# One scatter target for all experts, with gathers, matmuls and scatters in units of 128 rows

## The diff under test

`odd_sum`, the store that set it to zero, and the last DMA are gone: every expert's rows are added to `out`. The unit of work is 128 rows instead of 256, from the gather to the scatter. GpSimd issues seven gathers, then two scatters and up to two gathers in turn, so that nine gathers stand between the scatters. A pair of scatters waits until all earlier pairs have landed. On TensorE the order for unit u is: the products with W1 and W3 of u, the transpose of u + 1, the product with W2 of u - 1. Of ScalarE, TensorE and VectorE the diff below shows the new side alone; the old one stands in the listing above.

```diff
--- before.py
+++ after.py
@@ -250,8 +250,8 @@
         wlog = sb("wlog", [P, 2 * E])
         nm8 = sb("nm8", [P, E])
         rs8 = sb("rs8", [P, E])
-        act1 = [probs_all[:, 8 + 2 * i:10 + 2 * i, :] for i in range(2)]
-        hT = [probs_all[:, 12 + 2 * i:14 + 2 * i, :] for i in range(2)]
+        act1 = [probs_all[:, 8 + 2 * i, :].rearrange("p (t n) -> p t n", t=2) for i in range(2)]
+        hT = [probs_all[:, 12 + 2 * i, :].rearrange("p (t n) -> p t n", t=2) for i in range(2)]
         ysc = [zT_all[:, i, :].rearrange("p (i c) -> p i c", i=2) for i in range(2)]
         def dram(name, shape, dt):
@@ -262,8 +262,6 @@
-        odd_sum = dram("odd_sum", (B * S, D), F32)
@@ -325,12 +323,11 @@
-        gathered = [sem(f"gathered{i}") for i in range(E)]
+        gathered = [sem(f"gathered{i}") for i in range(E + 1)]
-        scattered = [sem(f"scattered{i}") for i in range(2)]
-        merged = sem("merged")
+        scattered = sem("scattered")
@@ -376,7 +373,9 @@
-        AHEAD_E = E
+        UNITS = 2 * E
+        AHEAD = 7
@@ -498,8 +497,6 @@
                     sp.wait_ge(kv_psum, SLOTS)
                     sp.dma_start(w1n[:, :, :], a["L1_ffn_W1"].rearrange("e (t p) c -> p (e t) c", p=P)).then_inc(ld_moe, 16)
                     sp.dma_start(w3n[:, :, :], a["L1_ffn_W3"].rearrange("e (t p) c -> p (e t) c", p=P)).then_inc(ld_moe, 16)
-                    sp.dma_start(odd_sum.rearrange("(p r) (h d) -> p (r h) d", p=P, h=2),
-                                 wg_pad[:, 0:64].unsqueeze(1).to_broadcast([P, 32, 64])).then_inc(rows_out, 16)
                     sp.dma_start(w2n[:, :, :], a["L1_ffn_W2"].rearrange("e c h -> c e h")).then_inc(ld_moe, 16)
             sp.wait_ge(z_ready[NMOE], B)
@@ -511,10 +508,8 @@
             sp.wait_ge(ids_stored, 16)
             sp.dma_start(ids[:, :].rearrange("p (e i) -> p e i", i=2), idscr.rearrange("e (p i) -> p e i", i=2)
                          ).then_inc(ids_ready, 16)
-            sp.wait_ge(rows_out, 48)
-            sp.wait_ge(scattered[0], 16 * E)
-            sp.wait_ge(scattered[1], 16 * E)
-            sp.wait_ge(merged, 16)
+            sp.wait_ge(rows_out, 32)
+            sp.wait_ge(scattered, 16 * UNITS)
         @block.gpsimd
         def _(pool):
@@ -690,39 +685,35 @@
                 if step == AT["constants_moe"]:
                     constants_moe()
-            def gather(e):
-                for k in (2 * e, 2 * e + 1):
-                    pool.indirect_dma_start(out=xg[:, k, :], out_offset=None, in_=zrows[:, :],
-                                            in_offset=bass.IndirectOffsetOnAxis(ap=ids[:, k:k + 1], axis=0)
-                                            ).then_inc(gathered[e], 16)
-
-            def scatter(e):
-                pool.wait_ge(y_ready, e + 1)
-
-                wait(pool, scattered[e % 2], 32 * (e // 2))
-                for i in range(2):
-                    k = 2 * e + i
-                    pool.indirect_dma_start(out=(out.rearrange("b s d -> (b s) d"), odd_sum)[e % 2],
-                                            out_offset=bass.IndirectOffsetOnAxis(ap=ids[:, k:k + 1], axis=0),
-                                            in_=ysc[e % 2][:, i, :], in_offset=None, compute_op=ALU.add,
-                                            ).then_inc(scattered[e % 2], 16)
+            def gather(u):
+                pool.indirect_dma_start(out=xg[:, u, :], out_offset=None, in_=zrows[:, :],
+                                        in_offset=bass.IndirectOffsetOnAxis(ap=ids[:, u:u + 1], axis=0)
+                                        ).then_inc(gathered[u if u < 2 else u // 2 + 1], 16)
+
+            def scatter(u):
+                pool.wait_ge(y_ready, u + 1)
+
+                wait(pool, scattered, 32 * (u // 2))
+                pool.indirect_dma_start(out=out.rearrange("b s d -> (b s) d"),
+                                        out_offset=bass.IndirectOffsetOnAxis(ap=ids[:, u:u + 1], axis=0),
+                                        in_=ysc[u // 2 % 2][:, u % 2, :], in_offset=None, compute_op=ALU.add,
+                                        ).then_inc(scattered, 16)
             pool.wait_ge(hot_low_ready, 1)
             tt(place[:, 1, 0:E * TP, :].rearrange("p (c e) k -> p c (e k)", e=E),
                hot_low[:, 0:E * TP, :].rearrange("p (c e) k -> p c (e k)", e=E),
                tilec[:, 0:TP].unsqueeze(2).to_broadcast([P, TP, E * 16]), ALU.mult).then_inc(hot_tiles, 1)
-            pool.wait_ge(rows_out, 48)
+            pool.wait_ge(rows_out, 32)
             pool.wait_ge(ids_ready, 16)
-            for e in range(AHEAD_E):
-                gather(e)
+            for u in range(AHEAD):
+                gather(u)
             for e in range(E):
-                scatter(e)
-                if e + AHEAD_E < E:
-                    gather(e + AHEAD_E)
-            pool.wait_ge(scattered[0], 16 * E)
-            pool.wait_ge(scattered[1], 16 * E)
-            pool.dma_start(out.rearrange("b (r s) d -> (b r) (s d)", r=16), odd_sum.rearrange("(a s) d -> a (s d)", a=128),
-                           accum_op=ALU.add, max_dma_last_dim=8192).then_inc(merged, 16)
+                scatter(2 * e)
+                scatter(2 * e + 1)
+
+                for u in (AHEAD + 2 * e, AHEAD + 2 * e + 1):
+                    if u < UNITS:
+                        gather(u)
         @block.scalar
         def _(act):
@@ -931,25 +922,23 @@
...
             act.wait_ge(hot_low_ready, 1)
             act.activation(place[:, 0, :, :], hot_low, ACT.Copy, scale=tokp[:, 0:1]).then_inc(hot_tiles, 1)
+            def turned_in(u):
+                act.wait_ge(xgT_psum, u + 1)
+                copy(xgT[:, u, :], lane_ps[u % 2][:, 0:P]).then_inc(xgT_ready, 1)
+
+            def gated(u):
+                act.wait_ge(up_psum, u + 1)
+                if u >= 2:
+                    act.wait_ge(hT_ready, u - 1)
+                act.activation(act1[u % 2], score_ps[u % 2][:, 0:S], ACT.Tanh, scale=0.5).then_inc(tanh1_done, 1)
+                act.wait_ge(ws_added, u + 1)
+                act.activation(wslot[:, u:u + 1], wlog[:, u:u + 1], ACT.Exp).then_inc(wslot_ready, 1)
             turned_in(0)
+            for u in range(UNITS):
+                if u + 1 < UNITS:
+                    turned_in(u + 1)
+                gated(u)
         @block.tensor
         def _(pe):
@@ -1283,51 +1272,46 @@
...
                              place[:, :, n, :], start=(c == 0), stop=(c == NT - 1))
             ins.then_inc(id_psum, 1)
+            def down(u):
+                pe.wait_ge(hT_ready, u + 1)
+                if u >= 2:
+                    pe.wait_ge(y_ready, u - 1)
+                for t in range(2):
+                    ins = mm(quad_ps[u % 2][:, 0:P], hT[u % 2][:, t, :], w2T[:, 2 * (u // 2) + t, :],
+                             start=(t == 0), stop=(t == 1))
                 ins.then_inc(down_psum, 1)
             pe.wait_ge(moe_wT, len(turn_moe))
+            def turn_in(u):
+                if u < 2:
+                    pe.wait_ge(gathered[u], 16)
+                else:
+                    pe.wait_ge(gathered[u // 2 + 1], 32)
+                if u >= 2:
+                    pe.wait_ge(ws_added, u - 1)
+                tr(lane_ps[u % 2][:, 0:P], xg[:, u, :], ident[:, :]).then_inc(xgT_psum, 1)
+
+            def up(u):
+                e = u // 2
+                pe.wait_ge(xgT_ready, u + 1)
+                mm(lane_ps[u % 2][:, S:S + 1], xgT[:, u, :], wg_pad[:, 120 + e:121 + e],
+                   start=True, stop=True).then_inc(ws_psum, 1)
+                if u >= 2:
+                    pe.wait_ge(hT_ready, u - 1)
+                for t in range(2):
+                    mm(score_ps[u % 2][:, P * t:P * t + P], w1T[:, 2 * e + t, :], xgT[:, u, :], start=True, stop=True)
+                    ins = mm(st_ps[u % 2][:, P * t:P * t + P], w3T[:, 2 * e + t, :], xgT[:, u, :], start=True, stop=True)
+                ins.then_inc(up_psum, 1)
             turn_in(0)
+            for u in range(UNITS):
+                up(u)
+                if u + 1 < UNITS:
+                    turn_in(u + 1)
+                if u >= 1:
+                    down(u - 1)
+            down(UNITS - 1)
         @block.vector
         def _(dve):
@@ -1658,30 +1642,30 @@
...
             pair = idpair[:, :].rearrange("p (e v k) -> p e v k", v=2, k=16)
             stt(idrows[:, :, :], pair[:, :, 1, :], float(P), pair[:, :, 0, :], ALU.mult, ALU.add).then_inc(idrows_ready, 1)
+            def weigh(u):
+                e = u // 2
+                dve.wait_ge(down_psum, u + 1)
+                dve.wait_ge(wslot_ready, u + 1)
                 if e >= 2:
+
+                    dve.wait_ge(scattered, 32 * (e - 1))
+                ts(ysc[e % 2][:, u % 2, :], quad_ps[u % 2][:, 0:P], wslot[:, u:u + 1], rs8[:, e:e + 1],
+                   ALU.mult, ALU.mult).then_inc(y_ready, 1)
+
+            for u in range(UNITS):
+                dve.wait_ge(ws_psum, u + 1)
```

(38 more changed lines are left out.)

## The computation

```python
def _L1_ffn_ref(x, Wg, W1, W2, W3):            # x (8, 256, 128): 2048 tokens; 8 experts, hidden 256
    b, t, c = x.shape
    e = Wg.shape[0]
    n = b * t
    capacity = max(1, int(CAPACITY_FACTOR * n / e))      # 256
    x_flat = x.reshape(n, c)
    scores = (x_flat @ Wg.T).T
    top_vals, token_idx = jax.lax.top_k(scores, capacity)
    token_w = jax.nn.softmax(top_vals, axis=-1)
    xg = x_flat[token_idx]
    h = jax.nn.silu(jnp.einsum('eic,ehc->eih', xg, W1)) * jnp.einsum('eic,ehc->eih', xg, W3)
    y = jnp.einsum('eih,ech->eic', h, W2) * token_w[..., None]
    out = jnp.zeros_like(x_flat).at[token_idx.reshape(-1)].add(y.reshape(-1, c))
    return out.reshape(b, t, c)

x = x + _L0_attn_ref(_layernorm(x, axis=-1), ...)      # state-space scan
x = x + _L0_xattn_ref(_layernorm(x, axis=-1), ...)     # attention to ctx_1024
x = x + _L0_ffn_ref(_layernorm(x, axis=-1), ...)       # one expert per token
x = x + _L1_attn_ref(_layernorm(x, axis=-1), ...)      # sign attention
x = x + _L1_xattn_ref(_layernorm(x, axis=-1), ...)     # masked attention to ctx_1024
x = x + _L1_ffn_ref(_layernorm(x, axis=-1), ...)       # the stage of this case
return x
```

## The kernel as it stood

| | before |
|---|---|
| median of 3 runs | 580.88 us (579.14 to 582.08) |
| the profiled execution, its time | 581.34 us |
| its span in the trace | 579.6 us |
| GpSimd (POOL) busy | 280.3 us (48%) |
| TensorE (PE) busy | 431.4 us (74%) |
| mean granted TensorE clock | 0.91 of full |

### Profiler output for the unedited kernel

How to read it: one execution, slowest core, us unless ns; L and a number is a source line. 1 busy time by engine, 2 the same in 40 slices (tenths; PEclk the granted TensorE clock), 3 DMA queues, 4 the chain that set the end, 5 groups by cost and what they waited for, 6 DMA issues and landing times.

```text
span 579.6 us, 10887 instructions
## 1 busy us (share of the span) xinstructions
PE 431.4 (74%) x3622; PEld 260.1 (45%) x3622; DVE 369.5 (64%) x1424; ACT 274.7 (47%) x649; POOL 280.3 (48%) x547
## 2 busy tenths in 40 slices
PE   2465988887888988989898999989797663128840
PEld 1242434544464664646465564443243532127730
DVE  6932766789969678797878757768411288712540
ACT  2212136768738568585757556666365231102210
POOL 8155634565456757557555656464020000227882
PEclk9999999999989999999999999999699655567985
DMA  7003441343341323414232331339200400001344
GB/s 186 10 28 92 125 113 31 93 120 105 83 119 40 109 68 87 141 34 119 58 92 59 92 85 41 99 85 255 66 3 2 145 1 1 0 11 51 42 34 83
DMA packets 55048, 43.57 MB, mean 75 GB/s; under 512 B 10105, under 2 KB 49489, under 8 KB 54865
## 3 DMA queue, kind: packets, MB, share of 16 engines
q1 hardware_dynamic: 50854, 39.46, 25.1%
q0 software_dynamic: 2960, 3.15, 3.7%
q10 hardware_dynamic: 1178, 0.27, 0.2%
HBM read 25.65 MB, written 17.87 MB: 75 GB/s over the span
## 4 chain that ended last, share of the span: by engine, by line
PE 42%; DVE 27%; POOL 10%; ACT 8%; issue 6%; DMA 3%; SPq 3%; POOLq 0%; ACTq 0%; DVEq 0%
PE pv_ps L1097 7%; DVE mx L1471 5%; PE work_ps L1162 5%; PE st_ps L1082 5%; ACT probs_all L808 4%; PE st_ps L1069 4%; DVE junk L1475 3%; PE score_ps L1056 3%; POOL out L705 2%; POOL odd_sum L705 2%; PE work_ps L1009 2%; DVE ei L1606 2%; PE work_ps L1024 1%; PE work_ps L994 1%; DVE zm L1529 1%
## 5 line engine op out<-in xcount | busy, mean ns | idle before, releaser
L808 ACT ACTIVATE probs_all<-st_ps 128x512 f32<-128x512 f32 x256 | 143.2, 594 | 52.8 <-PE st_ps L1082 51.9
L1475 DVE CUSTOM_DVE_ANT_0 junk<-score_ps,mask 128x256 bf16<-128x256 f32 x256 | 94.4, 418 | 48.6 <-PE score_ps L1056 48.2
L1056 PE MATMUL score_ps<-stk_all 48*128 48x256 bf16 x512 | 94.4, 293 | 12.3 <-DVE mx L1471 10.1
L1471 DVE TENSOR_REDUCE mx<-score_ps 128x2 f32<-128x512 f32 x128 | 83.7, 680 | 27.3 <-PE score_ps L1056 26.2
L1082 PE MATMUL st_ps<-stk_all 51*128 51x256 bf16 x512 | 84.2, 280 | 12.6 <-ACT probs_all L808 7.2
L1097 PE MATMUL pv_ps<-probs_all,vx 128*18 128x256 f32 x1024 | 69.4, 390 | 0.0
L1082 PEld LDWEIGHTS st_ps<-stk_all 51*128 51x128 bf16 x512 | 37.5, 96 | 55.7 <-issue 27.5
L1056 PEld LDWEIGHTS score_ps<-stk_all 48*128 48x128 bf16 x512 | 35.6, 98 | 31.3 <-DVE mx L1471 23.0
L1069 PE MATMUL st_ps<-mbias,identb 128*128 128x512 bf16 x128 | 43.5, 391 | 8.0 <-ACT probs_all L808 6.0
L594 POOL TENSOR_SCALAR shift<-mv_all 128x2 f32<-128x2 f32 x40 | 9.6, 240 | 67.6 <-DVE mv_all L1350 67.0
L762 ACT ACTIVATE z_all<-x_all,shift,inv_root 128x128 f32<-128x128 f32 x64 | 27.8, 489 | 17.0 <-POOL shift L597 16.9
(11 more groups left out here) (329 smaller groups left out, 950.8 us busy)
## 6 DMA issues: line engine op xcount, KB each, us to landing
stk_all<-kscr SPq DMA_DIRECT2D x32, 192.0 KB
stk_all<-qscr SPq DMA_DIRECT2D x32, 192.0 KB
hotw<-hotscr SPq DMA_DIRECT2D x8, 512.0 KB, 4.4
kscr<-kparts SPq DMA_DIRECT2D x16, 192.0 KB, 2.1
qscr<-qparts SPq DMA_DIRECT2D x16, 192.0 KB, 2.1
kscr<-kparts SPq DMA_DIRECT2D x16, 128.0 KB, 2.1
qscr<-qparts SPq DMA_DIRECT2D x16, 128.0 KB, 2.1
ctx_in<-in_ctx SPq DMA_DIRECT2D x8, 128.0 KB, 3.3
```

The costliest lines, as they stand in the source:

```text
L808: act.activation(probs[n % 12][:, :, :], st_ps[n % 2][:, :], ACT.Exp, scale=SCALE).then_inc(exp_done, 1)
L1056: ins = mm(score_ps[n % 2][:, S * i:S * i + S], qst[k % 3][r0:r0 + MROW, t, P * qt:P * qt + P], kst[k % 3][r0:r0 + MROW, t, :], start=True ...
L1471: dve.tensor_reduce(mx[k % 2][:, qt, 2 * pair:2 * pair + 2], s2, AX.X, ALU.max).then_inc(s_maxed, 1)
L1475: ins = dve.tensor_tensor_reduce(junk[m % 2][:, i, :], s2[:, i, :], mask[:, qt, :], 1.0, -3.0e38, ALU.mult, ALU.max, mx[k % 2][:, qt, h:h ...
```

## A guess before measuring

GpSimd's indirect transfers were taken to bound the kernel where the change acts. Terms of -9.4 (merge), +2.0 (later first scatters) and +3.8 us (waits for landings) summed to -3.6: 577.3 us against 580.88, range 574.6 to 580.8.

## Timing with the edit

Faster: a run takes 1.1% less time than it did.

The changed kernel takes 574.62 us (median of 4 runs, 573.47 to 575.62) against 580.12 us for the kernel before (median of 4 runs). The ratio is 0.989, with a 95% interval of 0.9859 to 0.9922. The forecast was 577.3 us; the time lies at the lower edge of its range, 574.6 to 580.8.

What follows compares the result with a forecast made beforehand.

Steps and rivals of the forecast that it cites:

- the zero store lies far earlier, off the path: Ahead of the gather and scatter stage: the zero store that disappears was said to be off the path, with no gain counted.
- The removed merge: At the kernel's end: of 10.1 us behind the last landing at 569.47, 0.7 stays as tail, so 9.4 us go.
- What the new order adds: In the gather and scatter stage: 2.0 us for later first results plus 3.8 us for pairs waiting on landings.
- The second scatter: Behind the seven gathers, ending about 527: first scatter at about 528, second at 531, an estimated 2 us lost.
- the price that the prediction halved: TensorE's matmul of 128 columns: about 0.43 us, half of the 0.85 of the first expert's 256 columns.
- the prediction's list of steps: Before the first scatter: transpose, copy, four matmuls, tanh, two VectorE products, the next unit's matmuls ahead of the down projection.
- with two gathers between to cover the landing: Between scatter pairs on GpSimd: two gathers (2.5 us) cover the 1.7 us wait for the previous pair's landing.
- With one gather or none between: Later scatter pairs: the single gather before expert 5 leaves 0.4 us; experts 6 and 7 pay 1.7 us each.
- The strongest rival that the prediction named: On GpSimd's queue: gathers and scatters delay each other, four covered pairs also pay 1.7 us each, 584.1 us; slower 0.12.

## Afterwards

### Why the prediction was wrong

**The main cause.** The gain does not come from the merge, the single target or the new order of gathers and scatters. It comes from the zero store of the 1 MB buffer, which the change deletes. That store stood in the queue of SyncE, the engine that issues the loads, ahead of a small load of row maxima for the attention. With the store put back into the changed kernel the time was 580.78 us against 574.62; with the store alone moved behind those loads, and everything else left as it was, the kernel before went from 580.15 to 573.73 us.

**The step that failed first** was the sentence that the zero store lies far earlier, off the path. Far earlier it does lie, at 394 us of 580, but it was on the path of what SyncE issued behind it. In the trace of the kernel before, SyncE needed 4.4 us to issue the store and 5.0 for the weight load behind it, so the small load was issued at 404.0 us instead of 399.4. TensorE stood for 4.7 us, and then ran at a granted clock of 0.50, against 1.00 in the changed kernel, where the wait was 0.3 us. Together they made 6.9 us at the first gather. The waits of before had this as a row of its own: a wait of TensorE of 4.7 us for one DMA, in a stretch in which no other wait of TensorE itself was over 0.5 us. The prediction looked only at the stage that the change names.

The Trainium skill, on the page "DMA: Bandwidth & Descriptors", section "Queues, rings and completion order", says that on each DMA engine the descriptors of one queue are consumed in ring order. The trace fits it: before, the small load, issued right behind the 1 MB weight load, landed at 409.69 us, 0.65 us behind that load (398.94 + 10.1). No run here shows the order on a single engine, and whole transfers need not land in the order of their issue: in the changed kernel the small load landed at 405.28 us, 0.5 us ahead of the weight load (395.11 + 10.7).

**The removed merge** was sized at 9.4 us. In the traces, 579.6 - 566.24 = 13.36 us stood behind the start of the last scatter before, and 573.9 - 569.06 = 4.84 after: 8.5 us. The row of the merge in the kernel before shows the difference:

```profile
570.07 0.94 POOL L724 DMA_DIRECT2D out<-odd_sum  x1 [2.27 <-DMA odd_sum<-zT_all,ids]
```

The merge starts 0.6 us behind the last landing (569.47) and its 7.9 us count from that start, so 8.5 us go; the end of the program behind it takes some 1.6 us (579.6 less 570.07 and 7.9), where the prediction had 0.7.

**What the new order adds** was sized at 5.8 us, and is 9.7: the start of the last scatter came 58.1 us behind the first gather, and 48.4 before. Three terms make the 3.9 us that were missing.

- The second scatter was expected 13.1 us behind the first gather and came at 14.6: +1.5. The delay is there at the first scatter already, which was expected at about 10.1 us and came at 11.7, after GpSimd had waited 2.98 us for its rows. The low clock of TensorE (0.57 of full from 517 to 524 us) does not explain it: the price that the prediction halved, 0.85 us for a matmul of 256 columns, comes from a stretch at 0.51 (524 to 530 us of the kernel before), and a matmul of 128 columns took 0.42 us as expected. What the prediction's list of steps lacks is seen in the rows of VectorE in the changed kernel: the weighing of the first unit's rows (L1652) comes behind the two gate products of the second unit. How the 1.5 us divide is not settled.

```profile
521.23 0.42 DVE L1662 SCALAR_TENSOR_TENSOR probs_all<-probs_all,score_ps 128x256 f32<-128x256 f32 x1 [2.07 <-ACT probs_all L933]
521.68 0.42 DVE L1664 SCALAR_TENSOR_TENSOR probs_all<-probs_all,st_ps 128x256 f32<-128x256 f32 x1
522.02 0.40 DVE L1652 TENSOR_SCALAR zT_all<-pv_ps,wslot,rs 128x128 f32<-128x128 f32 x1
```

- From one pair of scatters to the next, with two gathers between to cover the landing, 6.22 us were expected; four such periods took (551.25 - 525.58) / 4 = 6.42 each: +0.8 in all. A gather behind a scatter takes 1.02 us instead of 0.94, a scatter behind a gather 1.62 instead of 1.56.
- With one gather or none between, so that the landing is waited for, 5.4 us were expected; the three such periods took 5.91, 5.97 and 5.93: +1.6 in all. The chain of the changed kernel shows why:

```profile
551.25 3.27 DMA out<-zT_all,ids
554.52 0.02 issue
554.54 0.02 POOLq L337
554.56 0.50 issue
555.06 0.02 POOLq L337
555.08 0.19 issue
555.27 1.58 POOL out L697
```

Between the landing of a pair at 554.52 and the next scatter at 555.27 lie 0.75 us, where the prediction had taken the 0.30 us that separate two issues in a row.

So the stage was forecast 3.6 us shorter and became 1.2 us longer (62.9 us against 61.7). The forecast time was off by only 2.7 us by luck: the two errors, 4.8 us too hopeful on the stage (0.9 on the merge, 3.9 on the order) and 6.9 us missed on the store, partly cancelled.

**What was right.** The gathers between the scatters do cover the landing of the pair before: with all gathers put ahead of the first scatter the time rose from 574.6 to 579.9 us, and every later pair waited 2.4 to 2.5 us. The strongest rival that the prediction named, that gathers and scatters delay each other on their one queue so that covered pairs pay as well, did not happen: in the changed kernel the scatters behind two gathers start 0.30 us behind the gather, like any two issues in a row, and such a period grew by 0.2 us and not by 1.7.

### What to carry to other kernels

When a change deletes a transfer, look at what stands behind it in the same queue, however far that is from the stage that the change is about, and read which compute engine waits for that. Before rewriting a stage to save a buffer's clearing and merging, try to move the clearing to a place where its queue has nothing urgent behind it: here that one statement gave the whole gain. Two traces are best compared from the front: the first event that differs in time shows where to look, and an experiment on that event alone shows whether it is the cause. A difference can also be that of the execution: one run of a kernel with the store put back in pieces of 4 KB was 1.1 us late before the store was issued. A comparison of the changed stage alone would have shown a loss.

### What the runs showed of the hardware

The time in which a 1 MB transfer holds the issuing queue depends on what the queue holds already: the same zero store took 4.4 us to issue behind two weight loads and 0.61 us where only the small loads of `mT` stood ahead of it, and the 1 MB load of W2 took 3.65 to 4.75 us behind two weight loads, 5.01 with the zero store between, and 0.61 behind a store of the same size in pieces of 4 KB, which itself took 4.43. A scatter that waits for the landing of the one before started 0.75 us behind that landing, where two issues in a row lie 0.30 us apart. A stall of 4.7 us on TensorE was followed by a granted clock of 0.50, one of 2.2 us was not (1.00); after a stall of 4.5 us in another execution the clock had returned to 1.00 by 414 to 416 us, where in the kernel before that stretch was still at 0.50.
